# A graph network and a gated feed-forward block on one core: where a third bias is laid, how edge rows are scattered, and how surplus keys are dealt to the lists

## The chip, the cores and the metric

The kernel runs on one core of one Trainium2 chip. The metric is the device time of one execution in microseconds (us); lower is better. The core has five engines that work side by side: TensorE (PE; its weight loads are PEld), VectorE (DVE), ScalarE (ACT), GpSimd (POOL) and SyncE (SP). Each takes its instructions in program order and waits on semaphores.

## The reference

There are 50,000 nodes with 256 features and 25,000 edges, sorted by their end node.

```python
x = x + gnn(layernorm(x), edges)          # three layers: segment_sum(h[src] * norm, dst) + b, gelu after the first two
                                          # h = x @ W, every node has an edge to itself
w = layernorm(x) @ wr + br                # one weight for each node
sel = the 24,999 nodes with the largest w
y = (gelu(layernorm(x)[sel] @ w1 + b1) @ w2 + b2) * w[sel]
out = x + layernorm(x), and y added in the rows of sel
```

## The kernel before

The program runs in four stages with a barrier of all engines behind each.

**Node pass.** 196 tiles of 256 nodes go through all three layers as if no edge came in. The engines work in a hand-written software pipeline: each has a list of stages with a lag in tiles, and in each iteration it does each stage once for the tile that lags by so much. The iterations are unrolled by 28 (`U`), the first and some later stretches without a loop (`plain`), the others in a loop of 28-tile bodies (`turning`). For a tile and a layer PE transposes four blocks (`turn_rows`, L589), ACT rounds them to `xt_hi` (`high`, L637), DVE takes the rest, `xt_lo` (`low`, L746), and PE multiplies (`multiply`): a product of `two_ones` with `bias_mix` (L597, 512 columns) opens the PSUM bank with the bias, and twelve products of 256 columns (L394 to L396) follow. ACT's `gelu` (L648) makes the hidden rows of the first two layers. For the third, DVE's `residual` (L753) adds the bank to `xin`, and PE's next `multiply(2)` waits for that (`x2_done`), since there is one bank for each layer. `normalise` (L657) and `finish` (L668) are the two layer norms on ACT, and POOL raises the variances to a power (L537). Beside that POOL issues four indirect DMAs for most tiles: `note_last` (L513), `fetch_x` (L522) and `ask` (L530). In iterations 56 to 153 DVE also takes the statistics of the rows that `fetch_x` brought (L809).

**Edge passes.** Three passes over 196 tiles of 128 edges. POOL gathers rows by an indirect DMA (`fetch`, L1016), DVE adds the carry of the tile before (`carry`, L1186), PE sums rows of the same end node (L1074) and multiplies. In the last pass the finished rows `x2` either go by SP to `edge_out` (`store_edge`), or straight into `out` by an indirect DMA of POOL (`put`, L1031). `put` takes every fourth tile, 49 in all; it comes 24 tiles after the fetch. POOL also has a power for every four tiles (L1061), which waits for DVE's variances (L1234), and `fetch` stays at most seven tiles ahead of the sums, by the size of the `msg` ring.

**Selection.** SP loads the other 147 tiles back from `edge_out` and POOL scatters them into `out` (`scatter`, L1394). Meanwhile DVE finds the 24,999 largest weights among 128 x 588 candidates (a search by counts, for which PE sums over partitions, L1432), writes the chosen candidates' numbers to `keys`, and takes eight at a time with `max` and `match_replace`. `BASE` = 25 eights of each partition go to the lists: 24 of them as pairs on even and odd columns (L1547, L1551), the last from all 588 (L1553, L1555). What a partition holds above 200 is its surplus: four more eights (`SPILL`) go to `spill` (L1558), ACT writes it to DRAM twice and reads it back along a diagonal (L1381, L1386), and DVE sorts the result, `spread`, into further lists (L1569). The number of turns of the last stage is

```python
turns = 25 + ceil(most keys of a partition in spread / 8) + turns for what is left in keys
```

When all are done, DVE writes `lists_i` (L1594).

**Feed-forward.** In each turn eight lists of 128 rows are gathered, multiplied and scattered back (eight scatters a turn, L1655), in two halves of four lists. Each half transposes its rows (L1687) and runs the two layers on PE.

Of the kernel before, what the change touches and what calls it, by code (L numbers as in the profile page):

```python
# [12 lines left out]
P = 128  # L13
# [55 lines left out]
def gnn_ffn(nc, x, src, dst, W1, b1, W2, b2, W3, b3, wr, br, w1, fb1, w2, fb2, out):  # L69
# [21 lines left out]
    with ExitStack() as ctx:  # L91
# [239 lines left out]
        xd = ring("xd", [P, 7, 2, D])  # L331
        raw_dst = ring("raw_dst", [P, 2 * U, 6])
# [31 lines left out]

        n_line, xs_done, xc_done = (sem(k) for k in ("n_line", "xs_done", "xc_done"))
# [33 lines left out]
        with phase() as block:  # L399
# [163 lines left out]
            def _(pe):  # L563
# [16 lines left out]
                pe.wait_ge(s_bias, 2)  # L580

# [48 lines left out]
            def _(act):  # L630
                nc.scalar.preload_act_table(ACT.Gelu_apprx_tanh)

# [28 lines left out]

                def finish(v):
# [10 lines left out]
                stages = [(high(0), 3), (high(1), 5), (high(2), 7), (normalise, 2), (gelu(0), 4), (finish, 12), (gelu(1), 6)]  # L673
# [261 lines left out]
        XE_LD, E_ST, OUT_ST = (sems(k) for k in ("xe_ld", "e_st", "oute_st"))  # L935
# [30 lines left out]
        with phase() as block:  # L966
            @block.sync
            def _(sp):
# [21 lines left out]
                def store_edge(v):  # L990
                    if v.at(RING) != RING - 1:
                        sp.wait_ge(fin3_done, v.n + 1)
                        sp.dma_start(edge_out3[v.n], x2[:, v.at(U), :]).then_inc(OUT_ST[v.at(RING)], 16)
# [11 lines left out]
                for s in range(RING - 1):  # L1005
                    sp.wait_ge(OUT_ST[s], 16 * ROUNDS)

            @block.gpsimd
            def _(pool):
# [18 lines left out]
                def put(t):  # L1028
# [4 lines left out]
                                         oob_is_err=False).then_inc(OUT_ST[t % RING], 16)  # L1033
# [29 lines left out]
                pool.wait_ge(OUT_ST[RING - 1], 16 * ROUNDS)  # L1063
# [89 lines left out]
            def _(dve):  # L1153
# [60 lines left out]
                def residual_tile(v):  # L1214
                    dve.wait_ge(XE_LD[v.at(RING)], 16 * (v.turn(RING) + 1))
                    if not isinstance(v.n, int) or v.n >= U:
                        dve.wait_ge(OUT_ST[v.at(RING)], 16 * (v.turn(RING) - U // RING + 1))
# [44 lines left out]
        with phase() as block:  # L1262
# [39 lines left out]
        BASE = K_SEL // (P * 8) // 2 * 2 + 1  # L1302
        SPILL = 4
# [5 lines left out]
        spill_dram = dram("spill_dram", (2 * P * SPILL * 8,))  # L1309
        spill = sb("spill", [P, SPILL * 8])  # L1310
        spread = sb("spread", [P, SPILL * 8])
        top8 = sb("top8", [P, 8])
        counts = sb("counts", [P, 2])
# [4 lines left out]
        STORED = [t for t in range(ET) if t % RING != RING - 1]  # L1318
        MIDDLE = 120
# [25 lines left out]
        (f_got, f_split, c_step, c_cnt, c_tot, c_bits, c_ready, c_take, c_spill, c_spill_st, c_spread,  # L1345
         c_lift, c_iota, c_w, c_meta, c_meta_st) = (sem(k) for k in (
            "f_got", "f_split", "c_step", "c_cnt", "c_tot", "c_bits", "c_ready", "c_take", "c_spill", "c_spill_st",
            "c_spread", "c_lift", "c_iota", "c_w", "c_meta", "c_meta_st"))
        XO_LD, XO_ST = sems("xo_ld", XO), sems("xo_st", XO)
        NUMBER_DIGITS = -(-N.bit_length() // 2)  # L1350

        with phase() as block:
# [18 lines left out]
            def _(act):  # L1371
# [5 lines left out]

                SW = SPILL * 8
                act.wait_ge(c_spill, 1)
                for half in range(2):  # L1380
                    act.dma_start(spill_dram[half * P * SW:(half + 1) * P * SW].rearrange("(p r) -> p r", r=SW),  # L1381
                                  spill[:, :]).then_inc(c_spill_st, 16)
                act.wait_ge(c_spill_st, 32)
                diagonal = bass.AP(tensor=spill_dram.tensor, offset=spill_dram.offset, ap=[[SW, P], [SW + 1, SW]])
                with nc.allow_non_contiguous_dma(reason="a few thousand spilled keys"):
                    act.dma_start(spread[:, :], diagonal).then_inc(c_spread, 16)  # L1386

            @block.gpsimd
            def _(pool):
# [13 lines left out]
                g.memset(ox[:, :, :, :], 0.0)  # L1403

# [8 lines left out]
                pool.wait_ge(c_iota, 2)  # L1413
# [14 lines left out]
            def _(pe):  # L1428
# [9 lines left out]

                pe.wait_ge(c_cnt, 18 + NUMBER_DIGITS)
                for k in range(2):  # L1440
                    last = t_.transpose(bank[0][0:1, k * P:(k + 1) * P], counts[:, k:k + 1], ident[:, :])
                last.then_inc(c_tot, 1)

            @block.vector
            def _(dve):
# [37 lines left out]
                link(v_.tensor_copy(digits_f[:, :, :], digits[:, :, :]))  # L1483
                digits_f_flat = digits_f[:, :, :].rearrange("p d k -> p (d k)")
# [57 lines left out]
                for t in range(BASE // 2):  # L1542
# [9 lines left out]
                dve.wait_ge(c_take, (BASE - 1) * 2)  # L1552
                v_.max(lists[:, (BASE - 1) * 8:BASE * 8], keys[:, :]).then_inc(c_take, 1)  # L1553
                dve.wait_ge(c_take, BASE * 2 - 1)
                v_.match_replace(keys[:, :], lists[:, (BASE - 1) * 8:BASE * 8], keys[:, :], 0.0).then_inc(c_take, 1)  # L1555
# [4 lines left out]
                dve.sem_inc(c_spill, 1)  # L1560
                link(v_.tensor_scalar(equal[:, :], keys[:, :], 0.0, 0.0, ALU.is_gt, ALU.add, accum_out=counts[:, 0:1]))
                dve.wait_ge(c_spread, 16)

                v_.tensor_scalar(equal[:, 0:SPILL * 8], spread[:, :], 0.0, 0.0, ALU.is_gt, ALU.add,
                                 accum_out=counts[:, 1:2]).then_inc(c_cnt, 1)
                v_.memset(lists[:, BASE * 8:], 0.0)
                link(v_.memset(top8[:, :], 0.0))
                for k in range(SPILL):
                    link(v_.max(lists[:, (BASE + k) * 8:(BASE + k + 1) * 8], spread[:, :]))  # L1569
                    link(v_.match_replace(spread[:, :], lists[:, (BASE + k) * 8:(BASE + k + 1) * 8], spread[:, :], 0.0))  # L1570
                dve.wait_ge(c_tot, 18 + NUMBER_DIGITS)
                for k in range(2):
                    last = v_.reduce_max(tallies[0:1, k:k + 1], bank[0][0:1, k * P:(k + 1) * P], axis=AX_X)
                link(last)
                link(v_.tensor_scalar(tallies_i[0:1, 0:2], tallies[0:1, 0:2], 7.0, None, ALU.add))
                link(v_.tensor_scalar(tallies_i[0:1, 0:2], tallies_i[0:1, 0:2], 3, None, ALU.logical_shift_right))
                link(v_.tensor_copy(tallies[0:1, 0:2], tallies_i[0:1, 0:2]))
                v_.tensor_tensor(tallies[0:1, 2:3], tallies[0:1, 0:1], tallies[0:1, 1:2], ALU.add).then_inc(c_cnt, 1)
                dve.wait_ge(c_cnt, 19 + NUMBER_DIGITS)

# [280 lines left out]
```

## Time and profile before

| what | us |
|---|---|
| median of 3 runs (3921.62 to 3925.28) | 3923.98 |
| profiled execution, its own time | 3923.05 |
| its span, first to last instruction | 3921.2 |
| PE busy | 3465.0 |
| DVE busy | 2802.2 |
| POOL busy | 2572.5 |
| ACT busy | 2251.3 |

The span is the time between the first and the last instruction of the profiled execution. Busy times are sums over stages with different limits: the node pass lasts to about 1350 us, the edge passes to about 2444 us, the selection runs from 2456 to 2657 us, and the feed-forward stage from 2663 us to the end.

### The profile page before, as it was taken

To read this page: it belongs to the slowest core of one execution; us is meant where nothing else is said; L and a number is where in the kernel's file an instruction comes from. 1 tells how busy PE (TensorE), PEld (TensorE's weight loads), DVE (VectorE), ACT (ScalarE), POOL (GpSimd) and SP (SyncE) were. 2 spreads that over 40 slices of the span, in tenths; PEclk is the share of its full clock that TensorE was granted. 3 is DMA by queue.
4 is the path that set the end of the run, shared out by engine and by line. 5 is a ranking of instruction groups with operands and counts; after the bars stand their busy time and mean duration, and the time that the engine had idled before them with its cause. 6 is when DMAs were issued, how large, how long until landed. Compare 5 with 4: busy or idle time off the path is not lost. (4 is left out here: it accounts for less than half of the span.)

```text
span 3921.2 us, 89642 instructions
## 1 busy us (share of the span) xinstructions
PE 3465.0 (88%) x24452; PEld 3189.9 (81%) x24452; DVE 2802.2 (71%) x8607; ACT 2251.3 (57%) x4527; POOL 2572.5 (66%) x2713
## 2 busy tenths in 40 slices
PE   4999999999999699989989886106999999999998
PEld 3999899999999687879977665005999999999997
DVE  3888999999988688878879897663444444444454
ACT  2777677677777566755547666003555555555554
POOL 4887577777878787756657666775555555555555
PEclk7999999999999899999999999557999999999999
DMA  5988788888656488978878787561111111111110
GB/s 97 210 210 237 260 284 297 272 292 279 229 203 216 135 266 259 267 236 267 267 217 259 234 241 216 159 183 57 49 47 45 43 43 46 47 47 43 39 33 19
DMA packets 511161, 671.24 MB, mean 171 GB/s; under 512 B 99135, under 2 KB 341686, under 8 KB 510654
## 3 DMA queue, kind: packets, MB, share of 16 engines
q1 hardware_dynamic: 412946, 493.39, 39.9%
q0 software_dynamic: 93456, 173.60, 15.8%
q8 instruction: 154, 2.52, 0.3%
q14 instruction: 205, 1.68, 0.1%
q10 hardware_dynamic: 4400, 0.05, 0.1%
HBM read 322.17 MB, written 356.87 MB: 173 GB/s over the span
## 5 line engine op out<-in xcount | busy, mean ns | idle before, releaser
L1802 DVE TENSOR_TENSOR hid_lo<-hid,hid_hi 128x512 fp32r<-128x512 f32 x416 | 287.7, 692 | 585.8 <-ACT hid_hi L1763 585.8
L396 PE MATMUL bank<-w_hi,xt_lo 128*128 128x256 f32 x2352 | 664.1, 282 | 0.0
L395 PE MATMUL bank<-w_lo,xt_hi 128*128 128x256 f32 x2352 | 662.8, 282 | 0.0
L394 PE MATMUL bank<-w_hi,xt_hi 128*128 128x256 f32 x2352 | 662.4, 282 | 0.0
L1759 ACT ACTIVATE hid<-bank,fb_col 128x512 f32<-128x512 f32 x416 | 287.0, 690 | 553.1 <-PE bank L1699 553.0
L1016 POOL DMA_INDIRECT msg<-rows,got_src x392 | 376.7, 961 | 192.1 <-PE bank L1074 118.7
L637 ACT ACTIVATE xt_hi<-bank 128x512 fp32r<-128x512 f32 x588 | 310.4, 599 | 290.3 <-PE bank L589 288.1
L1713 PE MATMUL bank<-f_hi,hid_hi 128*128 128x256 f32 x1664 | 473.2, 284 | 0.0
L1716 PE MATMUL bank<-f_lo,hid_hi 128*128 128x256 f32 x1664 | 470.9, 283 | 0.0
L1715 PE MATMUL bank<-f_hi,hid_lo 128*128 128x256 f32 x1664 | 470.6, 283 | 0.0
L395 PEld LDWEIGHTS bank<-w_lo,xt_hi 128*128 128x128 f32 x2352 | 446.4, 190 | 26.4
L1655 POOL DMA_INDIRECT out_dram<-y,put_i x208 | 206.9, 995 | 385.5 <-DVE y L1814 339.6
L1074 PE MATMUL bank<-msg,same 128*128 128x256 f32 x1176 | 375.9, 402 | 90.9 <-DVE msg L1186 52.3
L394 PEld LDWEIGHTS bank<-w_hi,xt_hi 128*128 128x128 f32 x2352 | 447.7, 190 | 0.0
L396 PEld LDWEIGHTS bank<-w_hi,xt_lo 128*128 128x128 f32 x2352 | 446.7, 190 | 0.0
L746 DVE TENSOR_TENSOR xt_lo<-bank,xt_hi 128x512 fp32r<-128x512 f32 x588 | 369.2, 683 | 38.1 <-ACT xt_hi L637 38.0
L1186 DVE SCALAR_TENSOR_TENSOR msg<-bank,carry_by,msg 128x256 f32<-128x256 f32 x585 | 281.3, 481 | 114.4 <-PE bank L1074 63.8
L1116 ACT ACTIVATE et_hi<-bank 128x256 fp32r<-128x256 f32 x588 | 223.3, 380 | 214.7 <-PE bank L1084 213.1
L1697 PE MATMUL bank<-fx_hi,f_hi 128*128 128x512 f32 x832 | 330.2, 397 | 2.6 <-DVE wq L1797 2.6
L394 PE MATMUL bank<-w_hi,et_hi 128*128 128x256 f32 x1176 | 331.9, 282 | 0.0
L396 PE MATMUL bank<-w_hi,et_lo 128*128 128x256 f32 x1176 | 331.8, 282 | 0.0
L395 PE MATMUL bank<-w_lo,et_hi 128*128 128x256 f32 x1176 | 331.6, 282 | 0.0
(312 smaller groups left out, 10587.3 us busy)
## 6 DMA issues: line engine op xcount, KB each, us to landing
rows<-hid SPq DMA_DIRECT2D x392, 256.0 KB
rows<-n SPq DMA_DIRECT2D x196, 256.0 KB
rows<-eo SPq DMA_DIRECT2D x392, 128.0 KB
own<-rows SPq DMA_DIRECT2D x392, 128.0 KB
xin<-in_x_dram SPq DMA_DIRECT2D x195, 256.0 KB, 3.3
out_dram<-xin SPq DMA_DIRECT2D x195, 256.0 KB, 4.0
x_dst<-xd SPq DMA_DIRECT2D x98, 256.0 KB
own<-x_dst SPq DMA_DIRECT2D x196, 128.0 KB
```

What stands on the lines that cost most here:

```text
L394: nc.tensor.matmul(out_ps, hi(k), whi(k), start=False, stop=False, skip_group_check=True)
L395: nc.tensor.matmul(out_ps, hi(k), wlo(k), start=False, stop=False, skip_group_check=True)
L396: last = nc.tensor.matmul(out_ps, lo(k), whi(k), start=False, stop=(k == KC - 1), skip_group_check=True)
L637: nc.scalar.activation(xt_hi[:, l, v.at(2), :, :].rearrange("p k c -> p (k c)"), pT[l][:, :], ACT.Copy).then_inc(xh_done[l], 1)
L746: v_.tensor_tensor(xt_lo[:, l, v.at(2), :, :].rearrange("p k c -> p (k c)"), pT[l][:, :], xt_hi[:, l, v.at(2), :, :].rearrange("p k c -> p ...
L1016: g.indirect_dma_start(out=msg[:, t % 7, :], out_offset=None, in_=rows[layer], in_offset=bass.IndirectOffsetOnAxis(ap=ids, axis=0)).then_i ...
L1074: t_.matmul(pS[v.at(2)][:, 0:D], same[:, v.n, :], msg[:, v.at(7), :], start=True, stop=True).then_inc(sum_done, 1)
L1697: t_.matmul(pA[f % 2][:, :], f1_hi[:, i, u], fx_hi[:, k, i, :], start=(i == 0), stop=False)
L1713: t_.matmul(y_ps, hid_hi[:, s, rr], f2_hi[:, f, :], start=(f == 0 and r % 2 == 0), stop=False, skip_group_check=True)
L1715: t_.matmul(y_ps, hid_lo[:, s, rr], f2_hi[:, f, :], start=False, stop=False, skip_group_check=True)
L1716: last = t_.matmul(y_ps, hid_hi[:, s, rr], f2_lo[:, f, :], start=False, stop=last_f, skip_group_check=True)
L1802: v_.tensor_tensor(hid_lo[:, f % 4, :], hid[:, f % 2, :], hid_hi[:, f % 4, :].bitcast(F32), ALU.subtract).then_inc(hl_done, 1)
```

## The change

Three parts are changed.

1. In the node pass the bias of the third layer is no longer a product on PE. ACT copies a bias row (`bias_row`, in the memory of `w_in`, loaded by two DMAs of ACT's queue) into the PSUM bank (`lay_bias`), between `normalise` and `gelu(0)`, once `residual` has read the bank. PE's `multiply(2)` waits for that copy. One product at the start opens the bank.
2. In the last edge pass `put` takes 5 of 14 tiles in place of one in four: 70 tiles in place of 49. Tiles that go by `edge_out`: 126 in place of 147.
3. `BASE` is 24, of which 22 eights are taken as pairs of half-width lists and two from the full width. `SPILL` is 5. The surplus keys are numbered over all partitions: PE multiplies a triangular matrix with the counts, DVE makes `hot` (a one for the partition that a number falls to) and `parted3` (the keys by list) out of tables from POOL's iota, and 40 products on PE of 128 x 128 with 40 columns lay the keys into lists. The trip through DRAM and the sorting of `spread` go. The turns are 24 + ceil(sum of the surplus / 1024) + turns for what is left.

```diff
@@ node pass
+                t_.matmul(pM[2][:, :], two_ones[:, :], bias_mix[:, 2, :], start=True, stop=True).then_inc(opened, 1)
...
                         pe.wait_ge(xl_done[l], v.n + 1)
-                        at_least(pe, h_done[l] if l < 2 else x2_done, v.n)
-                        t_.matmul(pM[l][:, :], two_ones[:, :], bias_mix[:, l, :], start=True, stop=False, skip_group_check=True)
+                        if l < 2:
+                            at_least(pe, h_done[l], v.n)
+                            t_.matmul(pM[l][:, :], two_ones[:, :], bias_mix[:, l, :], start=True, stop=False,
+                                      skip_group_check=True)
+                        else:
+                            pe.wait_ge(laid_done, v.n + 1)
...
+                act.wait_ge(w_split, 6)
+                for s in range(2):
+                    nc.scalar.dma_start(bias_row[:, s * D:(s + 1) * D],
+                                        b3.rearrange("(o n) -> o n", o=1).to_broadcast([P, D])).then_inc(row_got, 16)
...
+                def lay_bias(v):
...
+                    at_least(act, x2_done, v.n)
+                    nc.scalar.activation(pM[2][:, :], bias_row[:, :], ACT.Copy).then_inc(laid_done, 1)
...
-                stages = [(high(0), 3), (high(1), 5), (high(2), 7), (normalise, 2), (gelu(0), 4), (finish, 12), (gelu(1), 6)]
+                stages = [(high(0), 3), (high(1), 5), (high(2), 7), (normalise, 2), (lay_bias, 8), (gelu(0), 4), (finish, 12), (gelu(1), 6)]
@@ last edge pass
+        SLOTS, PUT = 14, (1, 4, 7, 10, 13)
...
-                    if t >= 24 and (t - 24) % RING == RING - 1:
+                    if t >= 24 and (t - 24) % SLOTS in PUT:
                         put(t - 24)
@@ selection
-        BASE = K_SEL // (P * 8) // 2 * 2 + 1
-        SPILL = 4
+        BASE = K_SEL // (P * 8)
+        FULL = 2
+        SPILL = 5
...
-        STORED = [t for t in range(ET) if t % RING != RING - 1]
-        MIDDLE = 120
+        STORED = [t for t in range(ET) if t % SLOTS not in PUT]
+        MIDDLE = 100
...
+                g.iota(order_i, pattern=[[1, SW], [-P, SW + 1]], base=0, channel_multiplier=0).then_inc(c_iota, 1)
...
+                pe.wait_ge(c_hot, 2)
+                for j in range(SW):
+                    last = t_.matmul(bank[3][:, 0:SW], hot[:, SW - j:SW - j + P], parted3[:, j, :], start=(j == 0), stop=(j == SW - 1))
+                last.then_inc(c_laid, 1)
...
+                dve.wait_ge(c_rank, 1)
+                v_.tensor_scalar(place[:, 1:2], bank[0][:, 0:1], -1.0, None, ALU.mult)
+                link(v_.tensor_copy(place_i[:, 0:1], bank[0][:, 0:1]))
+                link(v_.tensor_scalar(place_i[:, 1:2], place_i[:, 0:1], P - 1, None, ALU.bitwise_and))
+                link(v_.tensor_copy(place[:, 0:1], place_i[:, 1:2]))
+                v_.tensor_scalar(hot[:, :], circle[:, :], place[:, 0:1], None, ALU.is_equal).then_inc(c_hot, 1)
+                link(v_.scalar_tensor_tensor(out=reached3, in0=order.rearrange("p (j t) -> p j t", t=SW + 1), scalar=place[:, 1:2],
+                                             in1=spill[:, :].rearrange("p (j o) -> p j o", o=1).to_broadcast([P, SW, SW + 1]),
+                                             op0=ALU.is_ge, op1=ALU.mult))
+                v_.tensor_tensor(parted3, reached3[:, :, 0:SW], reached3[:, :, 1:SW + 1], ALU.subtract).then_inc(c_hot, 1)
```

## Rows read from the trace of the kernel before

**Rows 1.** Windows: us, busy us (instructions) of PE, PEld, DVE, ACT, POOL, clock, DMA, GB/s.

```profile
2082.00:2175.00 93.00, 84.92 (x530) 69.15 (x529) 93.00 (x385) 67.02 (x193) 71.24 (x73) 1.00 0.87 264
2456.00:2660.00 204.00, 15.30 (x52) 12.63 (x52) 129.50 (x421) 3.71 (x2) 156.75 (x161) 0.50 0.57 178
2720.00:3890.00 1170.00, 1170.00 (x7587) 1064.67 (x7586) 567.55 (x1146) 623.66 (x949) 631.97 (x700) 1.00 0.14 42
```

**Rows 2.** Timeline of PE, feed-forward: start us, us, engine line op; first transposes of two turns.

```profile
2721.30 1.03 PE L1687 MATMUL bank<-ident,nx 128*128 128x128 f32 x8
...
2768.18 1.03 PE L1687 MATMUL bank<-ident,nx 128*128 128x128 f32 x8
```

**Rows 3.** The page's costliest groups: the scatters of the feed-forward stage.

```profile
L1655 POOL DMA_INDIRECT out_dram<-y,put_i x208 | 206.9, 995 | 385.5 <-DVE y L1814 339.6 <-issue 45.9
```

**Rows 4.** Windows, line L753 alone (one a tile): us, DVE busy (tiles), clock, DMA, GB/s.

```profile
130.60:253.30 122.70, 13.72 (x20) 1.00 0.91 215
501.40:545.10 43.70, 4.66 (x7) 1.00 0.87 296
791.30:848.70 57.40, 6.06 (x9) 1.00 0.88 299
1137.30:1293.90 156.60, 17.29 (x25) 1.00 0.60 207
```

**Rows 5.** Waits of DVE, 100 to 300 us: total us, times, longest us.

```profile
DVE shift_all L788 <- POOL rs_all L537: 22.0, 31, 1.5
```

**Rows 6.** Timeline of PE, node pass: the bias product and the next product.

```profile
609.72 0.39 PE L597 MATMUL bank<-bias_mix,two_ones 128*128 128x512 f32 x1
609.95 0.28 PE L394 MATMUL bank<-w_hi,xt_hi 128*128 128x256 f32 x1
```

**Rows 7.** Timeline of ACT, node pass: a copy of 512 columns out of PSUM, idle before.

```profile
612.00 0.60 ACT L637 ACTIVATE xt_hi<-bank 128x512 fp32r<-128x512 f32 x1 [1.39 <-PE bank L589]
```

**Rows 8.** Timeline of POOL, last edge pass.

```profile
2269.38 0.98 POOL L1016 DMA_INDIRECT msg<-rows,got_src  x1 [0.30 <-issue]
...
2406.18 0.97 POOL L1016 DMA_INDIRECT msg<-rows,got_src  x1 [0.30 <-PE bank L1074]
...
2408.81 1.04 POOL L1061 TENSOR_TENSOR rs_e<-veps,minus_half 128x4 f32<-128x4 f32 x1 [0.40 <-DVE veps L1234]
...
2412.63 1.03 POOL L1031 DMA_INDIRECT out_dram<-x,emit_i  x1 [0.30 <-issue]
2413.97 0.98 POOL L1016 DMA_INDIRECT msg<-rows,got_src  x1 [0.30 <-PE bank L1074]
```

**Rows 9.** Timeline of DVE, last edge pass: the carry that the fetch at 2269.38 served.

```profile
2273.30 0.47 DVE L1186 SCALAR_TENSOR_TENSOR msg<-bank,carry_by,msg 128x256 f32<-128x256 f32 x1
```

**Rows 10.** Waits of DVE, last edge pass, 2040 to 2420 us.

```profile
DVE msg L1186 <- issue: 22.7, 4, 6.3
```

**Rows 11.** Groups of POOL by line, 2455 to 2660 us: busy us, mean ns, idle before.

```profile
L1394 POOL DMA_INDIRECT out_dram<-xo,emit_i x147 | 143.9, 979 | 44.5 <-issue 40.0 <-DMA xo<-edge_out 4.6
```

**Rows 12.** Timeline of POOL, end of the selection.

```profile
2656.47 0.97 POOL L1394 DMA_INDIRECT out_dram<-xo,emit_i  x1 [0.30 <-issue]
2662.73 0.19 POOL L1631 COPY ask_i<-lists_i 128x4 int32<-128x4 int32 x1 [5.29 <-SPq L1618]
```

**Rows 13.** Timeline of DVE, making of the lists.

```profile
2605.78 0.83 DVE L1547 MAX8 lists<-keys 128x8 f32<-128x294 f32 x2
...
2607.49 0.77 DVE L1553 MAX8 lists<-keys 128x8 f32<-128x588 f32 x1
...
2609.17 0.77 DVE L1558 MAX8 spill<-keys 128x8 f32<-128x588 f32 x1
...
2624.10 0.19 DVE L1564 TENSOR_SCALAR_CACHE_REDUCE equal<-spread 128x32 f32<-128x32 f32 x1 [6.96 <-DMA spread<-spill_dram]
...
2630.94 0.79 DVE L1594 SCALAR_TENSOR_TENSOR lists_i<-lists,none 128x608 int32<-128x608 f32 x1
```

**Rows 14.** Timeline of PE, selection: one sum over partitions (a product counts as two).

```profile
2470.49 0.59 PE L1432 MATMUL bank<-cnt,ones 128*128 128x3 f32 x2 [38.92 <-DVE keys L1494]
```

More of the change, by code:

```diff
@@ L1004, in _ @@
                 last_visit(sp, [(load_own(2), 0), (load_x, 3), (store_edge, 22)], 22)
-                for s in range(RING - 1):
-                    sp.wait_ge(OUT_ST[s], 16 * ROUNDS)
+                for s in range(SLOTS):
+                    if s not in PUT:
+                        sp.wait_ge(OUT_ST[s], 16 * (ET // SLOTS))
             @block.gpsimd
@@ L1062, in _ @@
                                         ALU.pow).then_inc(pow3_done, 1)
-                pool.wait_ge(OUT_ST[RING - 1], 16 * ROUNDS)
+                for s in PUT:
+                    pool.wait_ge(OUT_ST[s], 16 * (ET // SLOTS))
             @block.tensor
@@ L1308, in gnn_ffn @@
         none = sb("none", [P, ALL * 8])
-        spill_dram = dram("spill_dram", (2 * P * SPILL * 8,))
-        spill = sb("spill", [P, SPILL * 8])
-        spread = sb("spread", [P, SPILL * 8])
+        spill = sb("spill", [P, SW])
+        spill_has = sb("spill_has", [P, SW])
+        earlier = sb("earlier", [P, P])
+        circle_i, circle, hot = sb("circle_i", [P, P + SW], I32), sb("circle", [P, P + SW]), sb("hot", [P, P + SW])
+        place, place_i = sb("place", [P, 2]), sb("place_i", [P, 2], I32)
         top8 = sb("top8", [P, 8])
-        counts = sb("counts", [P, 2])
+        counts, over = sb("counts", [P, 1]), sb("over", [P, 1])
         tallies = sb("tallies", [P, 3])
@@ L1376, in _ @@
                                      f2_in[:, :, :].rearrange("p k n -> p (k n)"), ACT.Copy).then_inc(f_split, 1)
[L1378 to L1386, printed above, removed]
             @block.gpsimd
@@ L1437, in _ @@
                     t_.matmul(bank[6][:, 0:3], ones[:, :], cnt[:, :], start=True, stop=True).then_inc(c_tot, 1)
[L1439 to L1442, printed above, removed]
+                pe.wait_ge(c_over, 1)
+                t_.matmul(bank[0][:, 0:1], earlier[:, :], over[:, :], start=True, stop=True)
+                t_.matmul(bank[1][:, 0:1], ones[:, :], over[:, :], start=True, stop=True).then_inc(c_rank, 1)
+                pe.wait_ge(c_over, 2)
+                t_.transpose(bank[2][0:1, 0:P], counts[:, 0:1], ident[:, :]).then_inc(c_rank, 1)
+                pe.wait_ge(c_hot, 2)
+                for j in range(SW):
+                    last = t_.matmul(bank[3][:, 0:SW], hot[:, SW - j:SW - j + P], parted3[:, j, :], start=(j == 0), stop=(j == SW - 1))
+                last.then_inc(c_laid, 1)
             @block.vector
@@ L1483, in _ @@
                 link(v_.tensor_copy(digits_f[:, :, :], digits[:, :, :]))
+                dve.wait_ge(c_bits, 3)
+                dve.wait_ge(c_iota, 3)
+                v_.tensor_copy(order, order_i)
+                v_.tensor_copy(circle[:, :], circle_i[:, :])
+                link(v_.tensor_scalar(place[:, 0:1], cand_no[:, 0:1], CAND / 2.0 - 1.0, 1.0 / CAND, ALU.add, ALU.mult))
+                link(v_.tensor_scalar(earlier[:, :], circle[:, SW:SW + P], place[:, 0:1], None, ALU.is_gt))
                 digits_f_flat = digits_f[:, :, :].rearrange("p d k -> p (d k)")
@@ L1541, in _ @@
                 halves = (slice(0, CAND, 2), slice(1, CAND, 2))
-                for t in range(BASE // 2):
+                HALVES = (BASE - FULL) // 2
+                for t in range(HALVES):
                     for h in range(2):
@@ L1551, in _ @@
                         v_.match_replace(keys[:, halves[h]], lists[:, o:o + 8], keys[:, halves[h]], 0.0).then_inc(c_take, 1)
[L1552 to L1555, printed above, removed]
+                for t in range(2 * HALVES, BASE):
+                    dve.wait_ge(c_take, t * 2)
+                    v_.max(lists[:, t * 8:(t + 1) * 8], keys[:, :]).then_inc(c_take, 1)
+                    dve.wait_ge(c_take, t * 2 + 1)
+                    v_.match_replace(keys[:, :], lists[:, t * 8:(t + 1) * 8], keys[:, :], 0.0).then_inc(c_take, 1)
                 dve.wait_ge(c_take, BASE * 2)
@@ L1567, in _ @@
-                link(v_.memset(top8[:, :], 0.0))
[L1568 to L1573, printed above, removed]
@@ L1574, in _ @@
-                link(last)
-                link(v_.tensor_scalar(tallies_i[0:1, 0:2], tallies[0:1, 0:2], 7.0, None, ALU.add))
-                link(v_.tensor_scalar(tallies_i[0:1, 0:2], tallies_i[0:1, 0:2], 3, None, ALU.logical_shift_right))
+                v_.tensor_scalar(spill_has[:, :], spill[:, :], 0.0, 0.0, ALU.is_gt, ALU.add,
+                                 accum_out=over[:, 0:1]).then_inc(c_over, 1)
+                v_.tensor_scalar(equal[:, :], keys[:, :], 0.0, 0.0, ALU.is_gt, ALU.add, accum_out=counts[:, 0:1]).then_inc(c_over, 1)
@@ L1582, in _ @@
+                link(v_.tensor_copy(lists[:, BASE * 8:BASE * 8 + SW], bank[3][:, 0:SW]))
                 spread_turns = dve.value_load(tallies_i[0:1, 1:2], min_val=0, max_val=SPILL)
```

51 lines of the change are left out of this document (34 added, 17 removed).

## The prediction

> **What bounds the kernel now.** I read the windows first, because the four stages have different limits and the page's totals mix them. In the feed-forward stage PE is busy in every microsecond of 1170 [rows 1]: what is left out there is worth its whole PE time. A turn lasts 2768.18 − 2721.30 = 46.88 us [rows 2], and 208 scatters at eight a turn are 26 turns [rows 3]. In the last edge pass it is DVE that is never idle (93.00 of 93.00 us), while PE and ACT have gaps [rows 1]. In the selection nothing is full: DVE is busy 129.5 of 204 us, and POOL's 156.75 leave out the 0.3 us between its DMAs [rows 1]; there the timelines must say who ends last.
>
> The node pass I read by the residual (L753, one a tile). Its period is 156.6/25 = 6.26 us late in the pass and 43.7/7 = 6.24 in an early loop, 57.4/9 = 6.38 in the middle, where DVE also takes the fetched rows' statistics, and 122.7/20 = 6.135 near the start [rows 4]. The first two are PE's pace. The third is DVE's. In the fourth DVE, started late, catches up with PE as fast as POOL's powers let it: it waited for them 31 times, 22.0 us in all [rows 5].
>
> **The change part by part.**
>
> *Turns: −46.9.* From the reference's inputs I count that the partitions hold 169 to 223 chosen keys. Above 200 there are some, dealt diagonally, and the 26 turns seen say that one more turn was needed than 25 [rows 3]. Above 192 the surplus is 855 keys, at most 31 in a partition, so 40 places hold it; 855/1024 rounds up to one turn: 24 + 1 = 25. One turn less is 46.9 us, all on PE's path [rows 1, 2].
>
> *Third bias: −22.* The product goes from PE: 609.95 − 609.72 = 0.23 us a tile [rows 6]. Where DVE paces (about 54 tiles) nothing is won. Near the start POOL paces DVE at 6.135, so of the 6.26 only a rest is left: the tiles that had already caught up with PE gain 0.13 each, 2.5 us. The stretches at PE's pace are tiles 47 to 74 and 131 to 189, less what lies at loop boundaries, 85 in all: 85 × 0.23 = 19.5. Bounds: POOL's 6.135 may hold in every stretch and ACT's laying may then add a little wait, which leaves 3; or the first 49 tiles gain in full too, 134 × 0.23 = 31. I take 22: in the first stretch it is POOL that DVE waits for [rows 5], in the later ones the period is PE's own [rows 4].
> ACT gets one more instruction, 512 columns out of SBUF into PSUM. The trace has no such copy; the nearest is one of 512 columns out of PSUM, 0.60 us, in front of which ACT idled 1.39 in that tile [rows 7]. So it fits, and 0.8 is left. The lower end is nothing (all in that idle time), the upper is 0.60 on the path of every tile (a rival below). It waits for `residual`; behind it in ACT's order stand `gelu(0)`, `finish` and `gelu(1)`, and PE's transposes wait for those. It also adds two DMAs at the start, before any product, costing nothing: DVE and PE still split weights then.
>
> *Puts: +8.* 21 more tiles go by POOL in the last edge pass. A put costs 2413.97 − 2412.63 = 1.34 us of POOL [rows 8], 28 us together. POOL's cycle of four fetches, a power and a put takes 2413.97 − 2406.18 = 7.79 us, which is just DVE's four tiles, and of it only the 0.40 us wait before the power (at 2408.81) is plainly free [rows 8]. Over 14 tiles POOL has 14 × 1.28 + 3.5 × 1.04 + 5 × 1.34 = 28.3 us to do (29.7 with that wait), against DVE's 14 × 1.95 = 27.3, so it falls behind by 0.07 to 0.17 us a tile. What covers it: the fetch at 2269.38 ended at 2270.36 and its rows were used at 2273.30 without a wait, so a landing needs at most 2.9 us [rows 8, 9], and the fetches at 2406.18 and 2413.97 were held by the ring (their wait is for PE's sums), so that they lead by more than that, by my estimate a tile's 1.95 us or a little over; and four times in the pass DVE stands at a loop boundary, 22.7 us in all [rows 10], in which POOL catches up. In five stretches of some 40 to 47 tiles the lag is 3 to 7 us, of which some 2.4 is covered: 1 to 4 us each, in four or five of them. I take 8; the bounds are 2 (lead never used up) and 28 (every put shows).
>
> *Selection: −15.* POOL ends it: the last scatter at 2656.47, the next stage's first work at 2662.73, 5.3 us behind it [rows 12]. A scatter costs (143.9 + 44.5)/147 = 1.28 us [rows 11], so 21 fewer take 26.9 off, and two larger tables by iota give back about 2: POOL would end near 2632.5. But then DVE ends last. Now it ends at 2630.94 + 0.79 = 2631.73 [rows 13]. Early on it gains three copies and compares, about 2.3 us. A half pair costs 2607.49 − 2605.78 = 1.7 us and a full eight 2609.17 − 2607.49 = 1.7 [rows 13]: one pair less, two full ones more (one to `lists`, one to `spill`), +1.7. The old tail after the fourth spill (2609.17 + 4 × 1.68 = 2615.9) lasts 15.8 us, with 6.96 of waiting for the trip through DRAM [rows 13]. The new one: two counts 1.5, place and `hot` 1.1, two operations over 1640 columns at the 0.77 to 0.83 us that 588 columns take [rows 13], 2.0 each with their fixed part, 4; the products; and 3.6 for the rest. A product of full f32 counts as two instructions on PE, the pair 0.59 us at clock 0.5 [rows 1, 14]; with 0.36 for the last one's own length, a step is 0.23, and 80 of them are 18 us at this clock, 9 at the full one. The engine stands before and is busy then, so I take 13: tail 23.
>
> The Trainium skill (TensorE: Matmul & The Clock Gate, LDWEIGHTS (loading the stationary operand)) says that a weight load takes as long as its number of columns over 1.2 in ns, 107 ns for 128, whatever the other side; 80 loads would be 8.5 us, and the predicted sum some 4.5 us lower. The row at 2470.49, with three columns to stream, has its two instructions 0.23 us apart, twice the rule's, so here the trace does not agree at that clock.
>
> DVE's end: 2631.7 + 2.3 + 1.7 + (23 − 15.8) = 2642.9, and with the same 5.3 behind it the stage starts at 2648.2: 14.5 earlier, say 15. Bounds: 6 (products 18 and operations of 1640 columns a half dearer) to 20 (products 9, a shorter way to the start, since no scatter has to land).
>
> **The sum**, against the profiled execution of 3923.05 (span 3921.2 and 1.85 around it; 0.9 under the median): 3923.05 − 46.9 − 22 + 8 − 15 = 3847.
>
> **Rivals.**
> 1. *The node pass gains nothing.* For it: DVE and POOL stand within 0.13 us of PE's pace [rows 4], and the laying waits for `residual`. Against: ACT's idle time [rows 7]. 3847 + 22 = 3869.
> 2. *POOL paces the last edge pass.* For it: the 7.79 [rows 8]. Against: the boundary stops [rows 10]. With 28 in place of 8: 3867.
> 3. *Every node tile gains 0.23*, DVE's stretches too, if its 6.38 is after all a wait on PE: 196 × 0.23 = 45 in place of 22: 3824. Against it stands that 6.38 is over PE's 6.26 [rows 4].
> 4. *No turn is saved* (the change doesn't do what it says): if the surplus were over 1024, a second turn would come: 3894. My count of 855 speaks against it.
> 5. *Slower: the laying sits in ACT's order.* If `residual` comes late, ACT waits and holds `gelu(0)`, `finish` and `gelu(1)`; PE's next transposes then stand. One place, price up to the copy's 0.60 us a tile [rows 7]: 196 × 0.60 = 118, from 3869 to 3987. It decides from (3932 − 3869)/196 = 0.32 us a tile. For it: the bank is single. Against: 1.39 us of idle time in each tile covers more than twice the copy.
>
> **How the numbers follow.** Forecast 0.58; rival 1 0.13; 2 0.12; 3 0.05; 4 0.03; 5 0.04; both of the first two at once 0.02 (3889); mishaps that I can't name, about no change, 0.03. The forecast's own range, by its bounds combined, is 3833 to 3860. The range of 3829 to 3872 takes in rivals 1 and 2 and leaves out the rest, 0.17. About 0.2%, 7.8 us, is what a measurement of this kernel can tell from no change. Only rival 5 is slower (0.04), the unnamed mishaps are the same (0.03), all else is faster: 0.93.
>
> **What would show it.** 200 scatters in place of 208. L753's period near 6.03 where it was 6.26, still 6.38 in the middle. ACT's idle time before L637 near 0.8, and PE's waits for the laying close to nothing. In the last edge pass, DVE waits for `msg` from DMA, a few us in all. In the selection DVE, not POOL, ends last, near 2643 less what the earlier stages save, with the 40 products taking 9 to 18 us. I am wrong if PE waits for ACT in each tile, if DVE's waits for gathered rows grow to tens of us, or if `lists_i` still comes before the last scatter.

## The result and the profile after

The changed kernel takes 3835.24 us (median of 4 runs, 3833.32 to 3838.2) against 3922.8 for the kernel before: a ratio of 0.978, with a 95% interval of 0.976 to 0.980. In a later measurement of five runs it took 3835.27. Forecast were 3847 and a range of 3829 to 3872.

The profiled execution took 3833.49 us, span 3831.7, 89.6 less than before's 3921.2. Where these went is read from landmarks, the same instruction in both traces: the last residual of the node pass, the first and last residual of the last edge pass, VectorE's first memset of the selection, GpSimd's first copy of the feed-forward stage, PE's first and last group of transposes there, the end. The table has the time from one landmark to the next, in us, for the profiled executions of both kernels and of three experiments that make one part of the change alone.

| stretch | before | after | forecast | bias alone | puts alone | lists alone |
|---|---|---|---|---|---|---|
| node pass | 1344.4 | 1320.9 | −22 | 1324.0 | 1345.3 | 1345.5 |
| edge passes 1 and 2 | 685.7 | 684.9 | 0 | 680.2 | 681.3 | 682.1 |
| last edge pass | 401.7 | 406.1 | +8 | 401.1 | 412.6 | 403.0 |
| from its last residual to the selection | 24.2 | 20.0 | 0 | 24.2 | 20.0 | 24.2 |
| selection | 206.8 | 191.1 | −15 | 206.9 | 178.7 | 213.8 |
| to the first transposes | 18.2 | 18.1 | 0 | 18.2 | 18.2 | 18.5 |
| to the last transposes | 1212.4 | 1164.6 | −46.9 | 1212.7 | 1211.6 | 1164.6 |
| to the end | 28.0 | 26.0 | 0 | 27.9 | 27.9 | 26.0 |

The first two edge passes, which the change does not touch, vary by 5.5 us from run to run, and the node pass of the changed kernel by up to 10 (1320.2 to 1329.8 in eight traces with the changed bias); the other rows repeat to about a microsecond, but for the last edge pass.

**Node pass.** Windows of the changed kernel, L773 alone (the residual, one a tile): us, busy us (tiles), clock, DMA share, GB/s. They answer to [rows 4].

```profile
130.60:253.00 122.40, 13.72 (x20) 1.00 0.96 218
493.20:535.40 42.20, 4.70 (x7) 1.00 0.90 306
812.10:844.00 31.90, 3.37 (x5) 1.00 0.85 285
1119.60:1270.80 151.20, 17.29 (x25) 1.00 0.63 215
```

A tile takes 42.20/7 = 6.03 and 151.20/25 = 6.05 us where it took 6.24 and 6.26: the product is gone in full. In the middle it is 31.90/5 = 6.38 as before, and near the start 6.12, where GpSimd's powers pace. ScalarE's timeline late in the pass shows the new instruction (L680) without a wait, and the idle time in front of L649 down from 1.39 us [rows 7] to 1.03, in a tile that is 0.21 us shorter. So the copy's 0.61 us added less than half of that to ScalarE's busy time (4.73 us a tile before, 5.02 after): it starts while the instruction before it still runs, at 1164.89 against 1165.01.

```profile
1162.46 1.58 ACT L649 ACTIVATE xt_hi<-bank 128x512 fp32r<-128x512 f32 x3 [1.03 <-PE bank L593]
1163.91 1.10 ACT L669 ACTIVATE n<-xin,shift_all,rs_all 128x256 f32<-128x256 f32 x2
1164.89 0.61 ACT L680 ACTIVATE bank<-w_in 128x512 f32<-128x512 f32 x1
1165.41 0.60 ACT L660 ACTIVATE hid<-bank 128x512 f32<-128x512 f32 x1
```

PE waited for the laying 8 times in the whole pass; this is a line of PE's waits from 50 to 1320 us (total us, times, longest):

```profile
PE bank L397 <- ACT bank L680: 17.8, 8, 10.1
```

In the kernel before the same wait was for `residual` itself, 14.5 us in 6 waits with a longest of 9.6; so what is new of it is some 3 us.

**Last edge pass.** VectorE's waits, changed kernel, 2000 to 2400 us; the first answers to [rows 10].

```profile
DVE msg L1210 <- issue: 19.7, 4, 5.3
DVE msg L1210 <- DMA msg<-rows,got_src: 7.0, 9, 2.2
DVE msg L1210 <- PE bank L1098: 6.6, 10, 1.2
```

The waits for gathered rows have come, as forecast, and stay small: 7.0 us in 9, where the kernel before had one of 1.7.

**Selection.** VectorE's timeline in the changed kernel, from the tables of 1640 columns to the start of the next stage; it answers to [rows 13].

```profile
2598.32 1.92 DVE L1613 SCALAR_TENSOR_TENSOR nx<-kept,place,spill 128x1640 f32<-128x1640 f32 x1
2600.27 1.82 DVE L1616 TENSOR_TENSOR y<-nx 128x1600 f32<-128x1600 f32 x1
...
2619.55 0.20 DVE L1629 COPY lists<-bank 128x40 f32<-128x40 f32 x1 [16.09 <-PE bank L1473]
2621.30 0.48 DVE L1641 TENSOR_SCALAR none<-lists 128x608 f32<-128x608 f32 x1 [1.55 <-issue]
2621.81 0.79 DVE L1642 SCALAR_TENSOR_TENSOR lists_i<-lists,none 128x608 int32<-128x608 f32 x1
2622.92 2.31 DVE L1865 TENSOR_TENSOR f_lo<-f_in,f_hi 128x2048 fp32r<-128x2048 f32 x1 [0.31 <-PEq L1385]
```

PE's part of it, and the windows of the products (us, busy us of PE, PEld, DVE, ACT and POOL, clock, DMA share, GB/s):

```profile
2602.15 17.29 PE L1473 MATMUL bank<-y,hot 128*128 128x40 f32 x80 [4.50 <-DVE y L1616]
```

```profile
2602.20:2619.40 17.20, 17.20 (x80) 17.09 (x80) 1.09 (x8) 0.00 (x0) 7.55 (x8) 0.50 0.41 146
```

VectorE now ends the stage, as forecast, and stands 16.09 us for the 80 instructions of the products, all of them at clock 0.50. Behind its last instruction (2622.60) the next stage starts after 0.3 us. GpSimd's last scatter had ended at 2611.89.

**Feed-forward.** From the page: 200 scatters where there were 208 [rows 3], so 25 turns.

```profile
L1703 POOL DMA_INDIRECT out_dram<-y,put_i x200 | 199.5, 997 | 370.3 <-DVE y L1862 325.7
```

**Two gains outside the forecast.** The stretch from the last edge pass to the selection is 4.2 us shorter, and the end of the program 2.0. Both are the drain that GpSimd does when a stage is over. First the kernel before, lines of what is recorded at the ends of the last edge pass (L966), of the selection (L1352) and of the feed-forward stage (L1618); the number after x1 is the duration in ns:

```profile
L966 POOLq DRAIN  x1: 8547/8547/8547, 2446.2 to 2446.2; - x1
...
L1352 POOLq DRAIN  x1: 3327/3327/3327, 2659.1 to 2659.1; - x1
...
L1618 POOLq DRAIN  x1: 5610/5610/5610, 3915.4 to 3915.4; - x1
```

The same three in the changed kernel:

```profile
L988 POOLq DRAIN  x1: 4055/4055/4055, 2426.5 to 2426.5; - x1
...
L1385 POOLq DRAIN  x1: 1612/1612/1612, 2613.6 to 2613.6; - x1
...
L1666 POOLq DRAIN  x1: 3650/3650/3650, 3827.8 to 3827.8; - x1
```

8.55 − 4.05 = 4.5 and 5.61 − 3.65 = 1.96 us are these two gains (the first to 0.3 us). The drain before the feed-forward stage is also 1.7 us shorter, which shows no more, since VectorE ends that stage.

### The profile page after: what moved, and what is told of

Its sections match the earlier page's. It is cut to its first block and busy times, and to the rows that moved or that the text cites. A ratio compares the mean times of both kernels' runs of the same rounds, so it can differ in the third digit from the quotient of the medians.

```text
span 3831.7 us, 88623 instructions
## 1 busy us (share of the span) xinstructions
PE 3402.8 (89%) x24036; PEld 3132.1 (82%) x24036; DVE 2787.2 (73%) x8562; ACT 2310.5 (60%) x4685; POOL 2542.5 (66%) x2688
## 3 DMA queue, kind: packets, MB, share of 16 engines
q0 software_dynamic: 92432, 173.57, 16.1%
## 5 line engine op out<-in xcount | busy, mean ns | idle before, releaser
L397 PE MATMUL bank<-w_hi,xt_hi 128*128 128x256 f32 x2352 | 670.2, 285 | 23.6 <-ACT bank L680 17.8
L1850 DVE TENSOR_TENSOR hid_lo<-hid,hid_hi 128x512 fp32r<-128x512 f32 x400 | 276.6, 691 | 562.4 <-ACT hid_hi L1811 562.3
L1807 ACT ACTIVATE hid<-bank,fb_col 128x512 f32<-128x512 f32 x400 | 275.9, 690 | 531.0 <-PE bank L1747 531.0
L1098 PE MATMUL bank<-msg,same 128*128 128x256 f32 x1176 | 376.2, 402 | 91.4 <-DVE msg L1210 53.5
L1761 PE MATMUL bank<-f_hi,hid_hi 128*128 128x256 f32 x1600 | 455.0, 284 | 0.0
L1764 PE MATMUL bank<-f_lo,hid_hi 128*128 128x256 f32 x1600 | 452.8, 283 | 0.0
L1763 PE MATMUL bank<-f_hi,hid_lo 128*128 128x256 f32 x1600 | 452.5, 283 | 0.0
L649 ACT ACTIVATE xt_hi<-bank 128x512 fp32r<-128x512 f32 x588 | 310.1, 599 | 154.4 <-PE bank L593 154.1
L766 DVE TENSOR_TENSOR xt_lo<-bank,xt_hi 128x512 fp32r<-128x512 f32 x588 | 369.0, 683 | 23.1 <-ACT xt_hi L649 22.7
L1745 PE MATMUL bank<-fx_hi,f_hi 128*128 128x512 f32 x800 | 317.2, 397 | 2.6 <-DVE wq L1845 2.6
```

Source lines behind the costliest of these rows:

```text
L397: nc.tensor.matmul(out_ps, hi(k), whi(k), start=False, stop=False, skip_group_check=True)
L649: nc.scalar.activation(xt_hi[:, l, v.at(2), :, :].rearrange("p k c -> p (k c)"), pT[l][:, :], ACT.Copy).then_inc(xh_done[l], 1)
L766: v_.tensor_tensor(xt_lo[:, l, v.at(2), :, :].rearrange("p k c -> p (k c)"), pT[l][:, :], xt_hi[:, l, v.at(2), :, :].rearrange("p k c -> p ...
L1098: t_.matmul(pS[v.at(2)][:, 0:D], same[:, v.n, :], msg[:, v.at(7), :], start=True, stop=True).then_inc(sum_done, 1)
L1745: t_.matmul(pA[f % 2][:, :], f1_hi[:, i, u], fx_hi[:, k, i, :], start=(i == 0), stop=False)
L1761: t_.matmul(y_ps, hid_hi[:, s, rr], f2_hi[:, f, :], start=(f == 0 and r % 2 == 0), stop=False, skip_group_check=True)
```

## The experiments

**One part alone.** Three kernels take one part of the change each: the third bias; the 70 puts; the lists. Their edits are the three sections of the diff. First the bias.

> The third bias alone is laid by ScalarE; puts and lists are those of the kernel before. Theory (the gain of the node pass is its own and stands at PE's pace: period 6.05 in place of 6.265 where PE paces, unchanged at 6.38 in the middle): 21 to 25 us under the kernel before, all of it by the end of the node pass. Rival (part of the gain seen in the node pass comes from another part of the change, or is given back in the edge passes): 0 to 12 us.

Measured: 3896.92 us, ratio 0.994 (0.992 to 0.995), 25.3 under the kernel before; in the trace 20.4 of it by the end of the node pass, where the period is as in the changed kernel, 5.5 in the first two edge passes, which vary by as much, and no other stretch moved by more than 0.6. The gain is the node pass's own. Then the puts.

> Only the scatters of the last edge pass are changed (5 of 14), with the bias product and the old lists. Theory (21 more puts cost the last edge pass about 4.5 us, and the selection is ended by POOL, so that 21 scatters of 1.28 us show in full there, with the old lists just done before): selection 27 us shorter, edge pass 4 to 8 longer, 19 to 27 us under the kernel before in all. Rival (every put shows on the edge pass, 28 us): within 4 us of the kernel before.

Measured: 3897.39 us, ratio 0.993 (0.992 to 0.995), 24.8 less. The selection is 28.1 us shorter (21 scatters are 26.9, the shorter drain 1.7); the last edge pass is 10.9 longer here, over the 4 to 8 expected, and the drain behind it 4.2 shorter. The rival, that each put shows, falls. Then the lists.

> Only the lists are changed (24 eights, surplus by 40 products), with the bias product and one put in four. Theory (one turn of 46.9 us less, and the longer making of the lists is hidden, since POOL still ends the selection some 15 us behind it): 200 scatters in the last stage, selection as long as before to 3 us, 44 to 50 us under the kernel before. Rival (the longer making of the lists shows in the selection): 30 to 38 us.

Measured: 3880.87 us, ratio 0.989 (0.987 to 0.991), 41.3 less: neither the one nor the other. The turn is there (1164.6 and 26.0 in the table), but the selection grew by 7.0, though VectorE ended at 2646.70, long before GpSimd's last scatter at 2663.35. GpSimd itself became slower. Its groups, lists alone, 2454 to 2666 us:

```profile
L1393 POOL DMA_INDIRECT out_dram<-xo,emit_i x147 | 147.1, 1001 | 44.5 <-issue 40.4 <-DMA xo<-edge_out 4.0
...
L1403 POOL IOTA y<- 128x1640 int32 x1 | 1.8, 1822 | 0.0
...
L1410 POOL COPY rs<-rs_e 128x196 f32<-128x196 f32 x1 | 1.0, 1003 | 0.0
L1412 POOL COPY shift<-shift_e 128x196 f32<-128x196 f32 x1 | 1.0, 982 | 0.0
```

The tables cost 1.8 + 0.4 + 0.4 us as thought, but some copies beside them take 1.0 where they took 0.7 to 0.8, and a scatter takes 1001 ns in the mean where it took 979 [rows 11], 3.2 us over 147. The scatters did not all grow: most take 0.97 us as before, and three take 1.87, 1.57 and 2.59. The longest runs beside VectorE's two operations over the wide tables, in the kernel with the lists alone:

```profile
2622.39 2.59 POOL L1393 DMA_INDIRECT out_dram<-xo,emit_i  x1 [0.30 <-issue]
```

```profile
2622.21 1.92 DVE L1589 SCALAR_TENSOR_TENSOR nx<-kept,place,spill 128x1640 f32<-128x1640 f32 x1
2624.16 1.82 DVE L1592 TENSOR_TENSOR y<-nx 128x1600 f32<-128x1600 f32 x1
```

In the changed kernel scatters of 1.87 and 1.56 us stand beside the same two operations. That these hold GpSimd up fits, but was not tried.

Together the three alone save 91.4 us, the change 87.6. They are not independent in the selection: the puts alone shorten it by 28.1 and the lists alone lengthen it by 7.0, but both give −15.8 and not −21.1, since with fewer scatters VectorE ends it.

**Fewer places for the surplus.**

```diff
-        SPILL = 5
+        SPILL = 4
```

> The changed kernel with four eights of surplus in place of five (32 places; the fullest partition has a surplus of 31): one full eight less, 32 products in place of 40, tables of 1056 columns in place of 1640. Theory (VectorE with the products ends the selection): 1.7 + 8 x 0.43 + 1.4 = 6.5 us less for it, of which POOL's last scatter, about 6 us behind, leaves 5 to 6: 3829 or 5 to 6 us under the changed kernel, still 25 turns. Rival (POOL's scatters already end the stage, or the products' length does not go by their number): within 2 us of the changed kernel.

Measured: 3832.01 us, ratio 0.977 (0.975 to 0.979). In the trace VectorE ends the stage 7.0 us earlier (2614.46 − 2430.73 = 183.7 after its start, against 190.8), and the selection takes 184.0. Of the measured times one shows it (3825.49, the profiled one) and three lie 3 us under the changed kernel, so only the trace settles it: the products and tables are on the path, and their length goes by their number (64 instructions of the products take 13.86 us where 80 took 17.29).

**The laying, twice.** The copy is done twice, the second time after the first.

```diff
...
+                    nc.scalar.activation(pM[2][:, :], bias_row[:, :], ACT.Copy).then_inc(laid_once, 1)
+                    act.wait_ge(laid_once, v.n + 1)
                     nc.scalar.activation(pM[2][:, :], bias_row[:, :], ACT.Copy).then_inc(laid_done, 1)
```

> The changed kernel, but ScalarE lays the bias row into the bank twice, the second time behind the first: some 0.65 us more of ScalarE in each of the 196 tiles. Theory (the laying lies in ScalarE's idle time, which is still 27.8 us in 26.5 tiles, 1.05 a tile, where PE paces): the node pass grows by 0 to 8 us. Rival (the laying sits on the path, since the layer's one bank is free only between the residual and the next products, and everything behind it in ScalarE's order waits): it grows by 0.3 to 0.65 a tile, 60 to 125 us.

Measured: 3837.34 us, ratio 0.978 (0.977 to 0.980). Late in the pass 25 tiles take the same 151.20 us as in the changed kernel, and ScalarE's idle time there is what shrank. First the window of the residual (now L775), then ScalarE's waits, 1130 to 1290 us, both of the kernel with two layings:

```profile
1127.50:1278.70 151.20, 17.29 (x25) 1.00 0.65 214
```

```profile
ACT xt_hi L649 <- PE bank L593: 10.1, 26, 0.4
```

0.39 us a tile are left of 1.03: the second copy costs 0.64 of idle time and, there, none of the path. The whole node pass took 1328.8 us in this trace, 7.9 more than in the changed kernel's: the upper end of the 0 to 8 expected, but inside the 1320.2 to 1329.8 over which the pass varies with one copy. The rival that would have made the change slower (60 to 125 us) falls by a wide margin.

**More puts.** Seven of 14 tiles, 98 in all.

```diff
-        SLOTS, PUT = 14, (1, 4, 7, 10, 13)
+        SLOTS, PUT = 14, (1, 3, 5, 7, 9, 11, 13)
...
-        MIDDLE = 100
+        MIDDLE = 78
```

`MIDDLE` is the number of scatters of the selection after which GpSimd makes two of its tables.

> The changed kernel with 7 of 14 tiles by put (98 in place of 70); 28 scatters fewer in the selection, where VectorE ends last anyway. Theory (GpSimd is at its limit in the last edge pass: 14 x 1.28 + 3.5 x 1.04 + 7 x 1.34 = 30.9 us for 14 tiles against VectorE's 27.3): the pass grows from 406 to 430 to 455 us, the selection stays at 191, so 25 to 50 us over the changed kernel. Rival (puts go into GpSimd's idle time and the lead of the fetches covers them): the pass grows by under 10 us.

Measured: 3865.16 us, ratio 0.986 (0.984 to 0.987), 30 over the changed kernel. The last edge pass takes 426.6 us, 20.5 more than in the changed kernel (406.1) and 25 more than with 49 puts, the stretch behind it 5.2 more (2.6 of it the drain, the rest later puts), the selection 3.1 more, which was not followed up. The pass is under the 430 expected, so covers were still found, but it is no longer VectorE's: its waits for gathered rows are 19.4 us in 29, where the changed kernel had 7.0 in 9. Windows of this kernel and of the changed one, each in the first third of the pass (VectorE's is the third busy time):

```profile
2060.00:2150.00 90.00, 76.06 (x451) 60.61 (x451) 80.99 (x329) 57.26 (x165) 72.23 (x73) 0.98 0.75 222
```

```profile
2058.20:2150.20 92.00, 82.09 (x504) 66.02 (x503) 89.41 (x368) 64.06 (x184) 72.73 (x73) 1.00 0.82 247
```

VectorE is busy 81.0 of 90 us with 98 puts, 89.4 of 92 with 70, and 93.00 of 93.00 with 49 [rows 1]. GpSimd does 73 instructions in each: it is at its limit, and what it spends on puts it takes from fetches (41 with 98 puts, 45 with 70, 48 with 49).

With 70 puts it is there too, if less. Windows of the same 49 tiles, from the 31st to the 80th residual, where VectorE comes to the first loop boundary of the pass: the kernel before, the changed kernel, 98 puts.

```profile
2086.28:2181.41 95.13, 86.88 (x540) 70.73 (x539) 95.13 (x395) 68.82 (x196) 72.88 (x75) 1.00 0.86 262
2062.06:2161.58 99.52, 88.36 (x540) 70.90 (x539) 96.09 (x394) 69.04 (x196) 79.73 (x79) 1.00 0.82 248
2062.19:2169.97 107.78, 91.34 (x540) 72.51 (x539) 97.52 (x395) 69.13 (x196) 86.58 (x87) 0.98 0.76 227
```

A tile takes 1.94, 2.03 and 2.20 us. For 14 tiles that is 28.4 us with 70 puts and 30.8 with 98, and the sums of GpSimd's work were 28.3 (in the prediction) and 30.9: over this stretch GpSimd paces both kernels. Between the loop boundaries behind it a tile takes 1.98 to 2.06 us with 49 puts and 1.99 to 2.01 with 70, so there the 70 cost nothing, and 2.12 to 2.14 with 98.

**Idle work on PE ahead of the products.** 14 products of `ident` with itself once the 24 eights are out, 10 more right before the 40, into a bank that nobody reads.

```diff
+                pe.wait_ge(c_take, BASE * 2)
+                for _ in range(14):
+                    t_.matmul(bank[7][:, 0:P], ident[:, :], ident[:, :], start=True, stop=True)
                 pe.wait_ge(c_over, 1)
...
+                for _ in range(10):
+                    t_.matmul(bank[7][:, 0:P], ident[:, :], ident[:, :], start=True, stop=True)
                 pe.wait_ge(c_hot, 2)
```

> The changed kernel with idle work on PE ahead of the 40 products: 14 products of ident with ident from the time the 24 eights are out, and 10 more right before the 40, all into a bank that nobody reads. Theory (the 17.3 us of the 80 instructions are the price at the lower granted clock, and PE stood before them): the clock is granted in full by the time they start, they take 8.5 to 11 us, and the selection gets 5 to 6 us shorter, where POOL's last scatter ends it. Rival (0.22 us is the price of such an instruction whatever the clock, or the clock does not rise): 16 to 18 us, no change.

Measured: 3834.03 us, ratio 0.978 (0.977 to 0.980), too near the changed kernel's 3835.24 to tell; in the trace the products took 14.18 us, and the selection 187.9 in place of 191.1. Neither theory had it: the clock did rise, and then fell again under the products. Windows of this kernel from the start of the products:

```profile
2600.00:2603.00 3.00, 2.96 (x27) 2.96 (x27) 1.14 (x9) 0.00 (x0) 2.39 (x3) 0.98 0.54 164
2603.00:2606.00 3.00, 3.00 (x19) 3.00 (x18) 0.00 (x0) 0.00 (x0) 2.33 (x3) 0.59 0.73 253
2606.00:2614.00 8.00, 8.00 (x39) 8.00 (x38) 0.00 (x0) 0.00 (x0) 2.92 (x3) 0.50 0.39 156
```

From start to start an instruction takes 0.112 us at first, at clock 0.98, and 0.213 at the end, at 0.50 (a window also counts an instruction that only reaches into it). Of the clock's two levels 0.50 is 1.2 GHz and 1.00 is 2.4. The price is the clock's, as the theory said; that the engine's standing still before them was the whole reason is not so, for PE was busy without a gap when it fell.

**Both together.** The same idle work and `SPILL = 4`.

> The same idle work on PE, and four eights of surplus in place of five. Theory (in the run with four eights the selection took 184.0 us, VectorE and POOL's last scatter ending it within 1 us of each other): the products get shorter by 6 us or so, POOL alone ends the stage, and the selection stays at 183 to 185: the time of the run with four eights. Rival (VectorE ended that run alone): 177 to 180.

Measured: 3827.29 us, ratio 0.976 (0.974 to 0.978). The selection took 182.3 us, VectorE ended 2.4 us before the next stage began, GpSimd ended it: the theory's case, a microsecond under its band. The time was to be that of the run with four eights and is 4.7 us under it; 1.7 of that is the selection's, and the intervals of the two ratios overlap.

**The changed kernel again, and a version that goes further.** The second kernel has the two edits above, and ScalarE does GpSimd's memset of `ox` and its four copies into `rs3` and `shift3`.

```diff
...
+                for to, of in ((rs3[:, :, 0:2], rs_all[:, LN2:IT, 2:4]), (rs3[:, :, 2], rs_e[:, :]),
+                               (shift3[:, :, 0:2], shift_all[:, LN2:IT, 2:4]), (shift3[:, :, 2], shift_e[:, :])):
+                    nc.scalar.activation(to, of, ACT.Copy).then_inc(c_moved, 1)
                 act.wait_ge(f_got, 16 * 4)
+                nc.scalar.activation(ox[:, :, :, :].rearrange("p k r d -> p (k r d)"),
+                                     f1_in[:, :, :].rearrange("p k n -> p (k n)"), ACT.Copy, scale=0.0)
...
-                g.memset(ox[:, :, :, :], 0.0)
...
-                g.tensor_copy(rs3[:, :, 0:2], rs_all[:, LN2:IT, 2:4])
-                g.tensor_copy(rs3[:, :, 2], rs_e[:, :])
-                g.tensor_copy(shift3[:, :, 0:2], shift_all[:, LN2:IT, 2:4])
-                g.tensor_copy(shift3[:, :, 2], shift_e[:, :])
...
+                pool.wait_ge(c_moved, 4)
                 g.tensor_scalar(rec3[:, :, :], rs3[:, :, :], 1.0, None, ALU.add).then_inc(c_meta, 1)
```

> The changed kernel as it is, beside the next one on the same chip. Theory (the size of the gain is not a matter of the chip or of one execution): 86 to 89 us under the kernel before. In its trace GpSimd's drain at the end of the edge passes lasts 4.05 us, at the end of the selection 1.61 and at the end 3.65, as in the other runs with the same numbers of indirect DMAs. Rival (the drains' lengths come by chance): other lengths.

Measured: 3835.27 us, ratio 0.977 (0.976 to 0.979), 89.4 under the kernel before, 0.4 over the band; the drains lasted 4.05, 1.61 and 3.65 us again.

> The changed kernel with idle work on PE ahead of the products, four eights of surplus, and GpSimd's memset of the row buffer and its four copies of scales and shifts given to ScalarE, which stands idle there (5.3 us of GpSimd). Theory (in the run with idle work and four eights POOL ended the selection at 182.3 us with VectorE 2.4 us ahead of it): VectorE ends it now, 180 us, 11 under the changed kernel: 3823 to 3826. Rival (ScalarE's copies delay VectorE's search or the landing of the last scatter ends the stage as before): 182 us or more, 3827 or over.

Measured: 3824.97 us, ratio 0.975 (0.974 to 0.976), 10.3 under the changed kernel on the same chip. The selection took 179.1 us with VectorE ending it (2610.76, the next stage 0.3 later). It beats both kernels. Four eights hold this input, whose fullest partition has a surplus of 31; with more than 32 the rest goes to further turns.

## Why the prediction was right, and where it was off

The direction, the parts and their order were right, and the time lies in the range, 12 us under the forecast. The points go by the profiled pair, where the gain was 89.6 us and 75.9 were forecast, 13.7 more:

- *Turns.* Right: 25, and 46.9 us. The stretch to the last transposes lost 47.8; of the other 0.9, the first half is 16.1 us long in place of 16.9, PE's clock having risen earlier in it (8.2 us after its start in place of 10.0).
- *Third bias, −22.* Right in place and size: −23.5 in this pair, −20 to −24 in seven of the eight traces that have it and −15 in one. By the residuals' starts, 17.8 of the 23.5 came in the two stretches at PE's pace (19.5 forecast) and 5.4 by the 47th tile (2.5 forecast). The period falls by 0.21 to 0.22, about the product's 0.23, where PE paces, by nothing where VectorE does, by 0.015 where GpSimd does. The step that laid the copy on ScalarE's idle time was right; I left 0.8 us of it and 1.03 were left, since the first copy partly overlaps its neighbour, and a second one still left 0.39.
- *Puts, +8.* The mechanism was right, the size is not fixed: +4.5 here, +10.9 with the puts alone, +5.6 to +9 in the others; why it varies was not tried. GpSimd's 28.3 us for 14 tiles came out, 28.4, but only up to the first loop boundary, and there 49 tiles lose 4.4 us. My five stretches of 40 to 47 tiles were wrong: VectorE's four stops come after the 80th, 108th, 136th and 164th tile. Between them nothing is lost, the 31 tiles behind the last lose 3.7 us, and the stops themselves are 3.0 us shorter (19.7 for 22.7), as the catching up wanted.
- *Selection, −15.* The sum was right (−15.8) by luck, by two errors that cancel. The products took 17.3 us where I took 13 from bounds of 9 and 18: I let the clock rise under them, and it stayed at 0.50. And the 5.3 us behind the last instruction, which I carried over from [rows 12], are GpSimd's: landing of the last scatter and a drain of 3.3 us. Behind VectorE it is 0.3. The step that failed is "with the same 5.3 behind it".
- *A term that was missing:* GpSimd's drains, −4.2 before the selection and −2.0 at the end. They are 6.2 of the 13.7 us. No row that I showed had them: GpSimd's gap of 11.13 us at the start of the selection was in the trace, and I read it as a barrier, which costs the same in both kernels.
- *The rest* is the puts, 3.5 less than forecast in this pair, and 0.8 to 1.5 us each in the node pass, the first two edge passes, the selection and the turns.

An instruction of the products took 0.112 us at clock 0.98 and 0.213 at 0.50, where all of the changed kernel's run. The rule of the Trainium skill (TensorE: Matmul & The Clock Gate, LDWEIGHTS (loading the stationary operand)), 107 ns for a load of 128 columns, comes out near the first and is half of the second. The 8.5 us that the prediction estimated by it for the products are 8.8 under the 17.3 measured.

## What to carry to other kernels

What stands behind the last instruction of a stage belongs to the engine that ends it: when another engine becomes the last, its own landing and drain count, not the old ones. Parts that free different engines of one stage do not add up; the table of one-part kernels shows it at once, and says that after this change the next microseconds lie with VectorE and PE in the selection (10.3 of them were found there). And an instruction given to an engine with 1.4 us of idle time a tile cost nothing here, nor did a second one, as long as some of that time was left, though a single buffer makes everybody wait for it.

## What the runs showed of the hardware that was not expected

**GpSimd's drain at the end of a stage goes with the number of its indirect DMAs, and not upward alone.** In the selection 126 scatters leave a drain of 1.61 us, 147 one of 3.33, and 98 one of 8.06; in the feed-forward stage 620 DMAs leave 3.65 and 644 leave 5.61. These two rises are 0.082 us a DMA (1.72/21 and 1.96/24). In the edge stage 637 leave 8.55, 658 leave 4.05, 686 leave 6.67, a rise of 0.093 a DMA from the second to the third; the node pass leaves 1.04 after 784. The same numbers gave the same drain in every run, twelve traces in all, whatever else the kernels had changed. A saw-tooth over the number of DMAs within a stage would look like this, but two or three counts a stage do not show one; what resets it was not tried.

**TensorE's granted clock fell while the engine was busy.** In the kernel with idle work and 40 products it was 0.98 at the start of the 40-column products of full f32, 0.59 over the next three microseconds and 0.50 from then on, with PE busy all the time (3.00 of 3.00, 8.00 of 8.00 us); it fell under the products in both other kernels with idle work too. In the feed-forward stage, with products of 512 and 256 columns, it stays at 1.00 [rows 1]. In the changed kernel it never rose in 17 us of such products.
